# Reordering ScalarE's attention ends, the first norm, the edge weights and a few low parts in a graph-transformer kernel

## The diff under test

It is made of these parts. In every attention ScalarE now copies the first spread sums, then the last head's turned probabilities (before: VectorE), then rounds the quarters placed behind the last head, then copies the second sums. The quarters are placed anew, and the temporal query and key weights are rounded inside the spatial attention instead of before it. The last quarter of `sp_v` gets its low part on VectorE, and the spatial query's and key's low parts alternate by half. The first norm's statistics come ahead of the edge work; the edge weights' exponential and their two and later three parts come later; `mix_q`'s low parts come ahead of the one-hot tables of group 2. The degree is reduced ahead of adding the identity. Two bias rows are added to each other first. The last output tile is stored in two halves.

```diff
-QUARTERS_BEHIND = [[], [0], [], [1], [2], [3], [4], [5, 6, 7]]
+QUARTERS_BEHIND = [[], [0], [1], [2], [3], [], [], [4, 5, 6, 7]]
+SPATIAL_QUARTERS = [[0], [1, 2], [3], [4, 5], [6], [7], [], range(8, 16)]
 LOW_ON_VECTOR = ...
-                 ("sp_k", range(DC))) for c in cs]
+                 ("sp_k", range(DC)), ("sp_v", (3,))) for c in cs]
 # sync
-            for t in range(NT):
-                sp.wait_ge(out_ready, t + 1)
-                sp.dma_start(out[t * P:(t + 1) * P, :], ZN[:, t, :]).then_inc(out_stored, 16)
+            sp.wait_ge(out_ready, 1)
+            sp.dma_start(out[0:P, :], ZN[:, 0, :]).then_inc(out_stored, 16)
+            for i in range(2):
+                sp.wait_ge(out_ready, 2 + i)
+                sp.dma_start(out[P:2 * P, i * N:(i + 1) * N], ZN[:, 1, i * N:(i + 1) * N]).then_inc(out_stored, 16)
 # tensor
-            keep_warm(8)
+            keep_warm(9)
             ...
-            keep_warm(9)
+            keep_warm(2)
             turn_tile("xT0", XN, LN_IN0, 0)
 # vector, attention
                     for h in pair_of(p - 1):
+                        if h == H - 1:
+                            invert_sums(1)
+                            continue
                         ...
                         v.tensor_copy(PT[:, h % 4, 0:w], bank(f"{name}.t{h}")[:, 0:w])...
-                        if h == H - 2:
-                            invert_sums(1)
 # vector, start
+            for t in range(NT):
+                dve.wait_ge(x_loaded[t], 16)
+                ln_stats(LN_IN0, t, X)
             dve.wait_ge(edges_loaded, 32)
             ...  (gate maximum, edge indices as floats)
-            for t in range(NT):
-                dve.wait_ge(x_loaded[t], 16)
-                ln_stats(LN_IN0, t, X)
+            for t in range(NT):
+                ln_apply(LN_IN0, t, X, XN)
             ...  (gateT read, gate_neg)
             for t in range(NT):
-                ln_apply(LN_IN0, t, X, XN)
+                turned_low("xT0", XT, t)
+            weight_low("mix_v")
             dve.wait_ge(gate_exp, 1)
             ...  (ewr, two parts)
-            for t in range(NT):
-                turned_low("xT0", XT, t)
-            weight_low("mix_v")
             ...
+            weight_low("mix_q")
             target_hots(2)
-            weight_low("mix_q")
 # the four operations that split ew (ew16, ew[:, 2:4]) move from behind source_hots(1) to behind diagonals("mix")
 # vector, degree
+            link(v.tensor_reduce(deg[:, :], adj[:, :, :], AX.X, ALU.add))
+            v.tensor_scalar(deg[:, :], deg[:, :], 1.0, None, ALU.add).then_inc(deg_ready, 1)
             for t in range(NT):
                 last = v.tensor_tensor(adj[:, t, token(t)], adj[:, t, token(t)], ident[:, :], ALU.add)
             link(last)
-            v.tensor_reduce(deg[:, :], adj[:, :, :], AX.X, ALU.add).then_inc(deg_ready, 1)
 # vector, spatial
+            weight_low("sp_v")
             for j in range(2):
                 ...  (QR[1] of half j)
-            for j in range(2):
                 key_low("sp", j, lambda c: scol[:, DC + c:DC + c + 1])
 # vector, end: the last tile's addition in two halves of 256 columns, out_ready after each
 # scalar, attention
-                    for n in QUARTERS_BEHIND[h]:
+                    if h == H - 1:
+                        if a:
+                            lows_there(act, ATTENTIONS[a - 1], 1)
+                        sums_copied(name, 0)
+                        w = 3 * P if causal else 4 * P
+                        filled(act, f"{name}.t{h}")
+                        s.copy(PT[:, h % 4, 0:w], bank(f"{name}.t{h}")[:, 0:w]).then_inc(read_of(f"{name}.t{h}"), 1)
+                    for n in (SPATIAL_QUARTERS if name == "sp" else QUARTERS_BEHIND)[h]:
                         round_quarter(quarters[n])
-                if a:
-                    lows_there(act, ATTENTIONS[a - 1], 1)
-                for j in range(2):
-                    job = f"{name}.r{j}"
-                    filled(act, job)
-                    s.copy(O[:, j, :], bank(job)[:, :]).then_inc(read_of(job), 1)
+                sums_copied(name, 1)
 # scalar, start: the edge weights' exponential moves behind turned_high("xT0") and the last two quarters of mix_v
 # scalar, spatial
             query_high("sp", lambda c: scol[:, c:c + 1])
-            weight_high("tm_q")
             act.wait_ge(key_bias, 1)
             key_high("sp", lambda c: scol[:, DC + c:DC + c + 1])
-            weight_high("tm_k")
-            attention("sp", "tm_v", "sp_o")
+            attention("sp", "tm_q", "tm_k", "tm_v", "sp_o")
 # gpsimd
+            rsqrt(LN_IN0)
             pool.wait_ge(dst_ready, 1)
             source_hots(0, range(1))
-            rsqrt(LN_IN0)
 # gpsimd, biases: row mix_p += row gnn, then one addition to each tile of X (before: two to each)
```

More of the change, by code:

```diff
@@ L528, in _ @@
                               .then_inc(params_loaded, 16)
-            for t in range(NT):
-                sp.wait_ge(out_ready, t + 1)
-                sp.dma_start(out[t * P:(t + 1) * P, :], ZN[:, t, :]).then_inc(out_stored, 16)
-            sp.wait_ge(out_stored, 16 * NT)
+            sp.wait_ge(out_ready, 1)
[3 more added lines that the diff above has]
+                sp.dma_start(out[P:2 * P, i * N:(i + 1) * N], ZN[:, 1, i * N:(i + 1) * N]).then_inc(out_stored, 16)
+            sp.wait_ge(out_stored, 16 * 3)
         @block.tensor
@@ L1459, in _ @@
             v.tensor_copy(edge_f[:, :, :], edge_i[:, :, :]).then_inc(dst_ready, 1)
-            dve.wait_ge(dst_ready, 1)
             for t in range(NT):
-                dve.wait_ge(x_loaded[t], 16)
-                ln_stats(LN_IN0, t, X)
+                ln_apply(LN_IN0, t, X, XN)
             filled(dve, "gateT")
@@ L1473, in _ @@
             dve.wait_ge(weight_parts, 1)
-            for t in range(NT):
-                turned_low("xT0", XT, t)
-            weight_low("mix_v")
+            dve.wait_ge(dst_ready, 1)
             filled(dve, "iota")
@@ L1513, in _ @@
             diagonals("mix")
+            link(v.tensor_copy(ew16[:, 0, :], ew[:, 1, :]))
+            link(v.tensor_tensor(ew[:, 2, :], ew[:, 1, :], ew16[:, 0, :], ALU.subtract))
+            link(v.tensor_copy(ew16[:, 1, :], ew[:, 2, :]))
+            link(v.tensor_tensor(ew[:, 3, :], ew[:, 2, :], ew16[:, 1, :], ALU.subtract))
             for g in PLAIN_ORDER[:-1]:
@@ L1550, in add_adj @@
                 stored(dve, job)
-            dve.wait_ge(biases_added, 2 * NT)
+            dve.wait_ge(biases_added, 1 + NT)
             for t in range(NT):
@@ L1791, in _ @@
                     .then_inc(split_low, 1)
-            for t in range(NT):
-                job = f"down.{t}"
-                filled(dve, job)
-                v.tensor_tensor(ZN[:, t, :], bank(job)[:, :], X[:, t, :], ALU.add).then_inc(out_ready, 1)
+            filled(dve, "down.0")
+            v.tensor_tensor(ZN[:, 0, :], bank("down.0")[:, :], X[:, 0, :], ALU.add).then_inc(out_ready, 1)
+            filled(dve, "down.1")
+            for i in range(2):
+                cs = slice(i * N, (i + 1) * N)
+                v.tensor_tensor(ZN[:, 1, cs], bank("down.1")[:, cs], X[:, 1, cs], ALU.add).then_inc(out_ready, 1)
         @block.scalar
@@ L1857, in performer_exp, with sums_copied @@
                 s.activation(PR[:, u, :], PR[:, u, :], ACT.Exp).then_inc(phi_exp, 1)
+            def sums_copied(name, j):
+                job = f"{name}.r{j}"
+                filled(act, job)
+                s.copy(O[:, j, :], bank(job)[:, :]).then_inc(read_of(job), 1)
             def attention(name, *meanwhile):
@@ L1933, in _ @@
             s.copy(bank("iota")[:, 0:N], iota16[:, :]).then_inc(full_of("iota"), 1)
-            act.wait_ge(gate_neg, 1)
-            s.activation(ew[:, 1, :], ew[:, 0, :], ACT.Exp, bias=gmax[:, 2:3]).then_inc(gate_exp, 1)
             for c in range(2):
@@ L1940, in _ @@
                 round_quarter(quarter("mix_v", c))
+            act.wait_ge(gate_neg, 1)
+            s.activation(ew[:, 1, :], ew[:, 0, :], ACT.Exp, bias=gmax[:, 2:3]).then_inc(gate_exp, 1)
             weight_high("mix_k")
@@ L2158, in _ @@
             weight_low("mix_p")
-            pool.wait_ge(hots_plain, len(PLAIN_ORDER))
-            for i, name in enumerate(("gnn", "mix_p")):
+            for name in ("gnn", "mix_p"):
                 slot = BIAS_ROWS.index(name)
                 pool.wait_ge(row_loaded[slot % ROWS], 16 * (slot // ROWS + 1))
-                for t in range(NT):
-                    g.tensor_tensor(X[:, t, :], X[:, t, :], row(name), ALU.add).then_inc(biases_added, 1)
-                    pool.wait_ge(biases_added, NT * i + t + 1)
+            g.tensor_tensor(row("mix_p"), row("mix_p"), row("gnn"), ALU.add).then_inc(biases_added, 1)
+            pool.wait_ge(biases_added, 1)
+            pool.wait_ge(hots_plain, len(PLAIN_ORDER))
+            for t in range(NT):
```

(2 more changed lines are left out.)

## What the kernel has to compute

```python
# layer 0
xn = layernorm(x)
adj = symmetric 0/1 adjacency of the 4096 edges + eye;  dinv = 1/sqrt(adj.sum(1))
x = x + (adj * dinv[:, None] * dinv[None, :]) @ (xn @ W_gnn) + b + linear_attention(xn)   # mix_v, mix_k, mix_q, mix_p
x = x + attention(layernorm(x), expert chosen by mean(x))                                 # ffn_q, ffn_k, ffn_v, ffn_o
# layer 1
xn = layernorm(x)
e = exp(edge_weight - max(edge_weight.max(), 0))     # scattered by src, dst: att
x = x + graph_mlp(att / rowsum, xn) + performer(xn)
sp = attention(ln(x) * w_s + b_s, expert)            # sp_q, sp_k, sp_v, sp_o
tm = xt + causal_attention(xt = ln(x) * w_t + b_t)   # tm_q, tm_k, tm_v, tm_o
x = x + cross_attention(sp, tm)                      # cr_q, cr_k, cr_v, cr_o
x = x + gelu(ln(x) @ W1.T + b1) @ W2.T + b2          # up_0..3, down_0..3
```

## Baseline

| | before |
|---|---|
| median of 3 runs | 335.53 us (334.78 to 337.05) |
| the profiled execution's own time | 334.69 us |
| its span | 332.9 us |
| TensorE (PE) busy | 318.9 us, 96% |
| weight loads (PEld) busy | 273.1 us, 82% |
| VectorE (DVE) busy | 226.5 us, 68% |
| ScalarE (ACT) busy | 196.2 us, 59% |
| GpSimd (POOL) busy | 192.1 us, 58% |
| granted TensorE clock | 1.00 in every stretch of 8 us but the last (0.88) |

### Its profile

How to read it: one execution, slowest core, us unless ns; L and a number is a source line. 1 busy time by engine, 2 the same in 40 slices (tenths; PEclk the granted TensorE clock), 3 DMA queues, 4 the chain that set the end, 5 groups by cost and what they waited for, 6 DMA issues and landing times. The chain is left out here.

```text
span 332.9 us, 6455 instructions
## 1 busy us (share of the span) xinstructions
PE 318.9 (96%) x2219; PEld 273.1 (82%) x2219; DVE 226.5 (68%) x426; ACT 196.2 (59%) x467; POOL 192.1 (58%) x169
## 2 busy tenths in 40 slices
PE   7999999999999999999979899999999998999996
PEld 7788786789776899977979678878899767999884
DVE  4999988759686603586597685075438888999700
ACT  3898979146993524344369992565827782675200
POOL 4878715136990673600256996474767891689900
PEclk9999999999999999999999999999999999999999
DMA  7970460039993161000049998054343652100000
GB/s 231 374 289 0 154 237 0 2 113 324 349 388 125 43 191 30 24 2 0 0 141 306 368 389 289 2 158 128 95 128 127 186 169 59 32 2 0 3 32 32
DMA packets 25842, 45.93 MB, mean 138 GB/s; under 512 B 3794, under 2 KB 3794, under 8 KB 25810
## 3 DMA queue, kind: packets, MB, share of 16 engines
q1 hardware_dynamic: 25522, 45.47, 41.0%
q10 hardware_dynamic: 288, 0.05, 0.1%
HBM read 44.99 MB, written 0.52 MB: 137 GB/s over the span
## 5 line engine op out<-in xcount | busy, mean ns | idle before, releaser
L2111 POOL TENSOR_TENSOR wl<-wraw,wh 128x512 fp32r<-128x512 f32 x120 | 162.0, 1350 | 58.6 <-ACT wh L1810 49.3
L1810 ACT ACTIVATE wh<-wraw 128x512 fp32r<-128x512 f32 (+1 forms) x136 | 78.3, 629 | 17.9 <-PE bank L570 6.9
L579 PE MATMUL bank<-XT,wh 128*128 128x256 f32 x208 | 51.4, 285 | 0.0
L579 PE MATMUL bank<-XT,wl 128*128 128x256 f32 x208 | 50.8, 283 | 0.0
L579 PEld LDWEIGHTS bank<-XT,wh 128*128 128x128 f32 x208 | 39.8, 191 | 1.1 <-issue 0.9
L579 PEld LDWEIGHTS bank<-XT,wl 128*128 128x128 f32 x208 | 39.8, 191 | 0.0
L2101 POOL TENSOR_TENSOR rstd<-ve,half 128x1 f32<-128x1 f32 x14 | 8.3, 596 | 45.4 <-DVE ve L1206 42.0
L1869 ACT ACTIVATE PR<-bank,nmax 128x256 f32<-128x256 f32 (+1 forms) x64 | 28.8, 464 | 5.9 <-DVE nmax L1384 3.0
L586 PE MATMUL bank<-XT,wh 128*128 128x256 f32 x208 | 28.7, 283 | 0.0
L586 PEld LDWEIGHTS bank<-XT,wh 128*128 128x128 f32 x208 | 26.6, 192 | 0.0
L566 PE MATMUL bank<-wh,XT 128*128 128x512 f32 x56 | 22.7, 406 | 0.7 <-POOL wl L2111 0.7
(11 more groups left out here) (322 smaller groups left out, 716.4 us busy)
## 6 DMA issues: line engine op xcount, KB each, us to landing
wraw<-in_weights SPq DMA_DIRECT2D x88, 256.0 KB, 5.1
wraw<-in_sp_w SPq DMA_DIRECT2D x28, 256.0 KB, 3.7
wraw<-in_ffn_w SPq DMA_DIRECT2D x24, 256.0 KB, 5.0
wraw<-in_tm_w SPq DMA_DIRECT2D x16, 256.0 KB, 5.6
rslot<-in_rows SPq DMA_DIRECT2D x9, 256.0 KB, 6.6
X<-in_x SPq DMA_DIRECT2D x2, 256.0 KB, 3.2
router_w<-in_routers SPq DMA_DIRECT2D x1, 512.0 KB
out<-ZN SPq DMA_DIRECT2D x2, 256.0 KB, 2.0
```

What stands on the lines that cost most here:

```text
L579: mm(ps[:, f * N:(f + 1) * N], part[:, token(2 * (j % 2) + f)], src[0][:, c, :], start=begin, stop=False, skip_group_check=True)
L1810: s.activation(parts(k)[0], raw(k, choice), ACT.Copy, scale=scale).then_inc(high_done, 1)
L2111: g.tensor_tensor(lo, raw(k, choice), hi.bitcast(F32), ALU.subtract).then_inc(low_done[0], 1)
```

## Measured

New time over old: 1.0069, so slower.

| | before | changed |
|---|---|---|
| median | 335.53 us (334.60 to 337.16, 9 runs) | 337.62 us (336.84 to 339.83, 9 runs) |
| ratio to before | | 1.0069, 95% interval 1.0043 to 1.0095 |
| profiled span | 332.9 us | 335.7 us |
| TensorE busy | 318.9 us | 319.3 us |
| VectorE, ScalarE, GpSimd busy | 226.5, 196.2, 192.1 us | 227.9, 197.6, 191.2 us |

The changed kernel is 0.7% slower, about 2.3 us. TensorE does the same work (319.3 us) and waits longer.

What follows compares the result with a forecast made beforehand. TensorE was taken to bound the kernel, busy 318.9 of 332.9 us, so only its waits could be won. Terms 2.3 + 0.7 + 0.2 - 2.1 = 1.1 us won gave 334.5 us, 8 times in 10 between 331.8 and 336.9 us.

Steps and rivals of the forecast that it cites:

- the spatial start: Start of spatial attention: waits for the key's low part (1.4 us) and GpSimd's low parts shrink, together 2.3 us won.
- The losses at the ends: Ends of feed-forward and cross attentions: second sums' copy and heads about 1.1 us later, 2.1 us lost for both.
- The graph stage: Graph stage: degree reduced ahead of 1.23 us of identity additions; norm, router and weights move up, about 0.7 us won.
- The start: Earlier first norm: wins nothing, as TensorE then meets the same wait for GpSimd's low parts of the key weight.
- The split store: Last output tile stored in two halves: 0.2 us won.
- The other side: Eight quarters behind last spatial head, 4.5 us, hold up temporal values' low parts; with 2.1 us lost, about 337.5 us.

Runs made afterwards that it cites:

- all six later traces: Changed kernel with ends' quarters after heads (336.97 us), thinned quarters (337.05), both (335.28), no attention part (335.05), late up_2 low parts (339.91), spatial quarters put back (338.48).
- the first four experiments: Changed kernel with: quarters after heads at two ends, 336.97 us; quarters between heads thinned, 337.05 us; both, 335.28 us; whole attention part undone, 335.05 us.

## Review

### Why the prediction was wrong

The prediction was 334.5 us, 1.1 us faster (335.53 less 1.1 us is 334.4 us); measured were 337.62 against 335.53 us, ratio 1.0069 (1.0043 to 1.0095). The side was wrong, and the time lies outside the range of 331.8 to 336.9 us.

**Main cause.** ScalarE rounds quarters of weights (128x512, 0.56 us each) where TensorE waits for ScalarE: four between the last head's probabilities and the second spread sums of the feed-forward and the cross attention, whose projection follows at once, and more of them between the heads. With the whole attention part of the change undone the kernel took 335.05 us (ratio 0.9973), so that part costs 3.2 us by the ratios and 2.6 us by the medians. With the quarters behind the last head rounded after the heads, and those between the heads thinned out, it took 335.28 us (0.9986): 2.8 of the 3.2 us, or 2.3 of the 2.6 us. The first of these two edits alone gave 336.97 us, the second alone 337.05 us. Each is thus worth about 1.7 us when the other is made; what each wins alone (1.7 and 1.0 us by the ratios, 0.7 and 0.6 us by the medians) is not well resolved.

**The failed step: the spatial start as a win of 2.3 us with no price.** The prediction took eight quarters away from before and behind the spatial attention's key and counted two waits there as won, that for the key's low part and that for the low part of the values. The waits went, and TensorE was 1.65 us better off at the first spatial scores, compared with just ahead of that stage. But the quarters went between the heads, where ScalarE was already busy for 9.56 of 10 us. It became busy for 10.00 of 10.00 us, TensorE waited 0.77 and 0.45 us for exponentials, and 1.33 us were given back by the second pair of heads, so that 0.3 us of the 2.3 us were left. With the quarters thinned out the first of these waits fell to 0.21 us and the second stayed, and 0.8 us were given back. With only the spatial quarters put back where they were, the kernel was 1.2 us slower, with overlapping intervals; in its trace the quarters' move had won 0.67 us at the start and lost 0.54 us behind it. Four of the eight had held up no exponential where they were: before, they filled the time between the key and the first exponential, and in the changed kernel ScalarE is idle there for 3.69 us. No run moves the other four alone. The same crowding cost 0.5 us in the feed-forward attention and 0.3 us up to the cross one's second pair, and there the waits went with the thinned quarters; neither was in the sum.

**The losses at the ends (2.1 us) had about the right size, in part by luck.** The prediction had ScalarE's copy of the second spread sums 1.1 us later and the heads with it, at the end of the feed-forward and of the cross attention. That copy was 1.15 us later; TensorE's projection waited 1.10 us at both ends instead of 0.27 us, 0.83 us more at each. Another 0.66 us went at the norm behind the cross attention, by a way the prediction didn't have: the quarters come later, so GpSimd's subtractions run beside VectorE's bias additions, 2.38 us instead of 1.28 us. With those subtractions put behind the norm the additions took 1.29 us and the wait for the normed tile fell from 1.30 to 0.68 us; that kernel took 339.91 us all the same, since the last weights' low parts then came late.

**The graph stage (0.7 us) came to nothing.** The prediction had the degree of the graph reduced ahead of adding the identity, and that did win: between the last one-hot products and the adjacency product TensorE gained 0.88 us. But the edge weights' four splits, which the prediction left unpriced, were moved into the same VectorE chain, 0.88 us from 41.49 us on, and TensorE had lost just that, 0.89 us, up to the one-hot products. At the adjacency product it stood 0.10 us ahead, as it had ahead of this stage (0.11 us). In all six later traces, which have the same stage, it changed nothing by more than 0.05 us either.

**The start was right in kind, but not worth nothing.** The prediction gave the earlier first norm no win, since TensorE would meet the same wait for GpSimd's low part of the key weight. TensorE turned the first tile 0.7 us sooner and then waited longer for that low part, 0.98 instead of 0.23 us, 0.31 us later than before. Still, with the attention part undone the kernel was 0.9 us faster than before (ratio 0.9953 to 0.9994), so the parts outside the attentions win together; which of them does is open. **The split store (0.2 us)** brought 0.1 us: the last matmul is 2.87 us later and the span 2.77 us longer.

**The other side.** The prediction's strongest way to a slower kernel was priced at 337.5 us, near the measured time, but went another way: eight quarters behind the last spatial head hold up the low parts of the temporal values. No such wait is in the trace; TensorE's place against before doesn't move between the spatial attention's second pair of heads (+1.19 us) and the cross one's first (+1.17 us).

### What to carry to other kernels

Work that is moved off one wait lands somewhere: read the busy share of its engine in the stretch where it goes, not over the span (ScalarE had 59% over the span and 96% there), and look for a pause of that engine first (here 3.69 us, just ahead). The share alone doesn't settle it: in the feed-forward attention, 88 to 98 us, ScalarE was busy for 9.58 us before and 8.98 us in the changed kernel, and yet TensorE then waited 0.45 us for an exponential that a quarter stood ahead of. Behind the last step of a stage, put what the next stage waits for first and filler after it; filler of 4 x 0.56 us ahead of one copy made TensorE wait 0.83 us longer at each of two ends. A filler's follower counts too: each quarter that ScalarE rounds later makes GpSimd subtract later, here beside VectorE's additions (1.28 to 2.38 us).

### What the runs showed of the hardware

VectorE and GpSimd slow each other in some operations only. Beside GpSimd's subtractions, two additions with both inputs in SBUF took 2.39 us instead of 1.29 us, and GpSimd took 6.22 us for four instead of the 5.35 us of four such without them. An addition with one input in PSUM took its usual 0.69 us in the same stretch. The Trainium skill, page "SBUF — State Buffer", section "SBUF: two separate sides", says that VectorE with two SBUF inputs and GpSimd share one pair of ports, and that the later one is fully blocked. The trace agrees on which operations are hit, and on the blocking: only one of the two additions was slowed, to 1.78 us instead of 0.68 us, and it ended 0.55 us behind the end of the subtraction that had started before it.

The granted TensorE clock changes from run to run of one kernel. Of the 35 runs of the kernel before that stood beside the first four experiments, 20 had a mean granted clock near 0.995 and a median of 335.03 us, and 14 a clock under 0.992 and 336.63 us. In the traces the fall to the lower level came mostly between 162 and 172 us, behind the small matmuls of the second router and their short waits, in four of the six traces with the attention part and in the one without it. It cost 0.4 us in the trace of the changed kernel and 2.3 us in that with the thinned quarters. Two traces must be compared with this in sight: here 0.38 us of the 2.8 us between them. The times keep their order when only runs with a mean granted clock of 0.992 or more are taken: medians of 335.03 us before (21 runs), 337.26 us changed (7), 335.12 us with both edits (11), 334.42 us without the attention part (8).
